# Attention chain on one core: where the shift rows are split and moved, and how long a projection holds its PSUM bank

## The chip, the cores and the metric

The kernel runs on one core of a Trainium2 chip. The metric is the device time of one execution in microseconds, the median of several runs. Times of single instructions come from one execution that the hardware profiler recorded.

## The reference

The input x has 16 sequences of 512 tokens with 256 features. Four residual blocks follow each other, each of the form x = x + attention(layernorm(x)), with 16 heads of 16 features:

```python
x = x + _L0_attn_a_ref(_layernorm(x, axis=-1), ...)   # causal, with biases
x = x + _L0_ffn_ref(_layernorm(x, axis=-1), ...)      # split: two classes of tokens
x = x + _L0_attn_b_ref(_layernorm(x, axis=-1), ...)   # rotary embedding
x = x + _L0_ffn_ref(_layernorm(x, axis=-1), ...)      # split again
```

The split block computes for each token the mean cosine between its query heads and a guide vector, scales it over all tokens to 0..1, and calls a token positive above 0.9. Each token attends only to tokens of its own class and to the first five tokens of its sequence; those five take the mean of both attentions. All arithmetic of the reference is fp32.

## The kernel before

**Stages, batches, slots.** The four blocks are stages 0 to 3 (causal, split, rotary, split). A stage runs over 16 batches (one sequence each), a batch over 16 slots. Slots are written out by hand for each engine; the engines run in order and meet only at semaphores (`Count` computes the value that each step waits for). Stages 1 and 2 are joined, since the rotary block doesn't need the classes; between stages 0 and 1, and between 2 and 3, all drains, because the classes need the extremes over all tokens.

**Scores in two forms.** For each head, q and k are split into bf16 parts stacked on 96 partitions (`q_stack`, `k_stack`; two more rows for masks). `max_tiles` (L1207, L1210) makes scores for the row maximum: four tiles of 128 queries a slot, in two PSUM banks in turn, six heads ahead. VectorE reduces each to a negated maximum (`maximum`, L887, into `neg_max`). `scores_t` (L1238, L1241) makes the transposed scores whose exponentials ScalarE takes (L1073); there the negated maximum must already be in the product. It comes in as two more rows of `q_stack`, from SHIFT on, against ones in `k_stack`: a high bf16 part and the remainder. `output_sums` (L1259) multiplies the exponentials with the values, fp32.

**The way of the shift rows.** For a group of four heads (g = 0 to 3) and four tiles, `neg_max` has 16 columns, in two buffers by group. PE transposes them in fp32 to 16 partitions x 128 (turn "sh", L1307). VectorE casts to bf16 (L926) and subtracts (L928) into `shift_rows`. ScalarE's queue issues two DMAs, one for each row of `q_stack` (L1094). The first `scores_t` of the group, at slot 4g, waits for both. Group g + 1's turn "sh" stands in slot 4g + 2; group 0 of the next batch in slot 14.

**Turns.** Everything but scores and sums shares one PSUM bank, `turn_ps`. Each use is a turn: PE fills the bank, ScalarE or VectorE drains it and increments `turn_free`, and PE may start the next turn. The tables `TURNS_FIRST` (stage 0) and `TURNS_LATER` say which turns stand in place 0 and place 1 of each slot. The order on PE within a slot is: four scores_t matmul pairs, scores tiles 0 and 1, turns of place 0, output sums, scores tiles 2 and 3, turns of place 1. On VectorE the turns of place 0 come after the maximum of tile 1, those of place 1 after that of tile 3. On ScalarE the turns of a place come after the exponential of that place, and the shift DMAs of a slot after those of place 1.

The turns, by name: xt/nx transposed normalised input, qk/nq projections (0 and 1 are q, 2 and 3 are k) of stage 0's own input and of the next stage's, v/nv values, sim and simt similarity, ex, xo, xs the five special queries, og and ot the transposed output, out the output projection. Each drained q or k projection goes to `qk_f` (fp32), and unless rotary is to come, to the high part in `parts`; q of a split stage is also squared. GpSimd then makes the middle and low parts. SyncE's queue stores parts and values to HBM and loads them for the batch that follows.

**Norm statistics.** `NXT_STATS_AT` says at which (slot, tile) VectorE takes the statistics of the batch before, after its turn "out"; GpSimd makes the deviation, and VectorE normalises from slot 8 on.

Of the kernel before, what the change touches and what calls it, by code (L numbers as in the profile page):

```python
# [24 lines left out]
ALU = mybir.AluOpType  # L25
# [46 lines left out]
    2: ([("sh", 0, 1)], [("qk", 2, 0)]),  # L72
# [10 lines left out]
    14: ([("sh", 1, 0)], [("nv", -1, 1)]),  # L83
# [3 lines left out]
    2: ([("sh", 0, 1)], []),  # L87
# [3 lines left out]
    6: ([("sh", 0, 2)], [("out", -1, 1)]),  # L91
    7: ([("og", 0, 0)], [("xo", 0, 0)]),
    9: ([("nx", -1, 0)], [("nx", -1, 1)]),
    10: ([("sh", 0, 3)], [("nq", -1, 2)]),
# [3 lines left out]
    14: ([("sh", 1, 0)], [("nv", -1, 1)]),  # L98
# [6 lines left out]
NXT_STATS_AT = {(6, 0): 0, (6, 2): 1, (7, 0): 2, (7, 1): 3, (7, 2): T}  # L105
# [172 lines left out]
def hybrid_blocks(nc, x_in, w, consts, out):  # L278
    ctx = ExitStack()
    with ctx:  # L280
# [59 lines left out]
        neg_max = sb("neg_max", [P, 2, G, T])  # L340
        shift_rows = sb("shift_rows", [G * T, 2, P], BF16)
# [28 lines left out]

        class_t = cls[:, 0:2, :].bitcast(BF16)
# [17 lines left out]

        def is_projected(s, n, k):  # L390

            return k == "qk" or (k == "nq" and next_split(Batch(s, n).s))

        projected = Count(sem("projected"), steps_of(
            lambda s, b: [t for t in turn_steps(s, b) if is_projected(s, b + t[0], t[1][0])],
            lambda s: [t for t in turn_args[1](s) if is_projected(s, t[0], t[1][0])],
            lambda s: [t for t in finish_turns(s) if is_projected(s, NB - 1, t[0])]))

# [29 lines left out]
        shift_in = Count(sem("shift_in"), steps_of(*shift_args), 2 * 16)  # L428
# [269 lines left out]
        def _(pool):  # L698
# [11 lines left out]
            def prepare(B, f, side):  # L710
# [102 lines left out]
        def _(dve):  # L813
# [63 lines left out]
            def maximum(B, h, t):  # L877
                kind = STAGES[B.s]

                g = h // G  # L880
                if h % G == 0 and t == 0 and (g >= 2 or not B.first):

                    turn_full.wait(dve, B + (0 if g >= 2 else -1), "sh", (g - 2) % NG)
# [3 lines left out]
                nc.vector.tensor_reduce(neg_max[:, g % 2, h % G, t:t + 1], bank[:, 0:n], AX.X, ALU.max,  # L887
                                        negate=True).then_inc(max_done.sem, 1)

# [114 lines left out]
            def first(B):  # L1004
# [9 lines left out]
                for h in range(AHEAD):  # L1014
                    for t in range(T):
                        maximum(B, h, t)
                    if h == G:
                        take_turn(B, "sh", 0)
# [447 lines left out]
```

## Time and profile before

| | |
|---|---|
| median of 3 runs | 4659.86 us (4656.82 to 4660.36) |
| profiled execution | 4656.82 us, of which 4655.0 are its span |
| PE busy (matmuls) | 4350.4 us, 93% |
| VectorE (DVE) busy | 3066.8 us, 66% |
| ScalarE (ACT) busy | 2503.3 us, 54% |
| GpSimd (POOL) busy | 1657.1 us, 36% |
| granted clock of PE over the span | 0.978 |
| chain that ended last | PE 69%, VectorE 19%, DMA 5%, issue 4% |

A busy share is a mean over stages. Where PE is busy nearly all the time, the time of a slot is what PE's own instructions take, plus any moment at which it waits. PE waits rather rarely, so the list of its waits is short, and the timeline shows where a wait would arise if something came later. The ends of matmuls are modelled; the starts of successive matmuls tell more than their durations.

### The profile page before, as it was taken

How to read it: one execution, taken by the hardware profiler on the slowest of the kernel's cores; microseconds unless marked ns; L12 is line 12 of the kernel's file. 1: busy time of each engine (PE TensorE's matmuls, PEld its weight loads, DVE VectorE, ACT ScalarE, POOL GpSimd, SP SyncE). 2: the span in 40 equal slices, each digit the busy share in tenths (PEclk: the TensorE clock that was granted, in tenths of full speed). 3: DMA queues.
4: the chain of work that ended last, by engine and by line, in shares of the span. 5: the costliest groups of instructions: out<-in, count | busy, mean ns of one | idle time of the engine just before them, and what ended most of it. 6: DMA issues, size and time to landing. Idle time of an engine off the chain costs nothing.

```text
span 4655.0 us, 70408 instructions
## 1 busy us (share of the span) xinstructions
PE 4350.4 (93%) x26116; PEld 1909.3 (41%) x26116; DVE 3066.8 (66%) x6320; ACT 2503.3 (54%) x3362; POOL 1657.1 (36%) x922
## 2 busy tenths in 40 slices
PE   4999999999969999999999999999999699999999
PEld 2555555555523444444443333333333233333333
DVE  4655555555447777776777676766766388888886
ACT  1454555555425555555555655565556265566565
POOL 2364655555422435445445333243343300000000
PEclk8999999999979999999999999999999699999999
DMA  4454545454323343343343343342433233333331
GB/s 129 137 158 129 166 128 171 137 164 134 117 79 90 111 122 105 108 133 101 106 137 99 114 126 106 104 128 88 126 111 99 84 87 92 91 88 91 92 92 36
DMA packets 310085, 525.38 MB, mean 113 GB/s; under 512 B 66029, under 2 KB 243953, under 8 KB 293361
## 3 DMA queue, kind: packets, MB, share of 16 engines
q1 hardware_dynamic: 259568, 485.19, 35.9%
q10 hardware_dynamic: 50176, 35.69, 2.4%
q8 instruction: 209, 3.42, 0.3%
q14 instruction: 132, 1.07, 0.1%
HBM read 317.10 MB, written 201.46 MB: 111 GB/s over the span
## 4 chain that ended last, share of the span: by engine, by line
PE 69%; DVE 19%; DMA 5%; issue 4%; ACT 2%; POOL 1%; ACTq 0%; DVEq 0%; POOLq 0%; SPq 0%
PE o_ps L1259 14%; PE scores L1207 14%; DVE neg_max L887 13%; PE scores_t L1238 11%; PE turn_ps L1289 10%; PE turn_ps L1336 5%; PE turn_ps L1296 5%; PE turn_ps L1265 5%; DMA q_stack<-shift_rows 5%; PE turn_ps L1301 1%; DVE xn L853 1%; PE scores L1210 1%; PE scores_t L1241 1%; DVE bn L835 1%; DVE shift_rows L928 1%
## 5 line engine op out<-in xcount | busy, mean ns | idle before, releaser
L887 DVE TENSOR_REDUCE neg_max<-scores 128x1 f32<-128x512 f32 (+3 forms) x4096 | 2453.5, 633 | 1194.4 <-PE scores L1207 732.9
L1073 ACT ACTIVATE probs<-scores_t 128x1024 f32<-128x1024 f32 (+2 forms) x2048 | 1851.1, 943 | 1206.7 <-PE scores_t L1238 899.6
L1207 PE MATMUL scores<-k_stack,q_stack 98*128 98x512 bf16 (+4 forms) x4096 | 1286.7, 369 | 107.1 <-DVE neg_max L887 55.4
L1238 PE MATMUL scores_t<-q_stack,k_stack 100*128 100x512 bf16 (+3 forms) x4096 | 1028.1, 362 | 62.0 <-DMA q_stack<-shift_rows 60.8
L1259 PE MATMUL o_ps<-probs,values 128*32 128x512 f32 (+1 forms) x8192 | 1011.8, 566 | 0.0
L1207 PEld LDWEIGHTS scores<-k_stack,q_stack 96*128 96x128 bf16 (+1 forms) x4096 | 358.2, 97 | 1308.0 <-DVE neg_max L887 1056.0
L1238 PEld LDWEIGHTS scores_t<-q_stack,k_stack 100*128 100x128 bf16 x4096 | 389.7, 98 | 523.1 <-issue 111.4
L738 POOL TENSOR_TENSOR parts<-qk_f,parts 128x1024 bf16<-128x1024 f32 x128 | 272.9, 2132 | 544.5 <-ACT parts L1119 521.0
L758 POOL TENSOR_TENSOR sim_inv<-sim_parts,minus_half 128x64 f32<-128x64 f32 x32 | 337.7, 10552 | 204.1 <-DVE sim_parts L961 204.1
L751 POOL TENSOR_TENSOR x_res<-x_res,o_bias_s 128x1024 f32<-128x1024 f32 x32 | 76.0, 2375 | 924.1 <-DMA x_res<-x_after 924.1
L706 POOL TENSOR_SCALAR var_eps<-mean_var 128x4 f32<-128x4 f32 x64 | 14.7, 230 | 936.6 <-DVE mean_var L842 936.6
L1115 ACT ACTIVATE qk_f<-turn_ps 128x512 f32<-128x512 f32 x192 | 114.6, 597 | 313.8 <-PE turn_ps L1289 313.7
L740 POOL TENSOR_TENSOR rest<-qk_f,parts 128x1024 f32<-128x1024 f32 x128 | 273.1, 2133 | 10.0
L742 POOL TENSOR_TENSOR parts<-rest,parts 128x1024 bf16<-128x1024 f32 x128 | 272.6, 2130 | 10.0
L1259 PEld LDWEIGHTS o_ps<-probs,values 128*32 128x32 f32 x8192 | 161.7, 108 | 269.4 <-issue 178.5
L1210 PE MATMUL scores<-causal_qk,ident_b 128*128 128x128 bf16 x1024 | 218.1, 223 | 0.0
L1241 PE MATMUL scores_t<-causal_kq,ident_b 128*128 128x128 bf16 x1024 | 192.9, 220 | 0.0
L726 POOL TENSOR_TENSOR rest<-qk_f,sin_t 128x1024 f32<-128x1024 f32 x32 | 75.7, 2365 | 273.4 <-ACT qk_f L1115 271.1
L1080 ACT COPY out_sums<-o_ps 128x512 f32<-128x512 f32 x256 | 151.0, 590 | 33.9 <-PE o_ps L1259 33.9
L952 DVE TENSOR_TENSOR x_res<-turn_ps,x_res 128x512 f32<-128x512 f32 x128 | 88.5, 691 | 113.6 <-PE turn_ps L1336 113.6
L1265 PE MATMUL turn_ps<-ident,out_sums 128*128 128x128 f32 x1024 | 155.7, 274 | 3.0 <-ACT out_sums L1080 2.1
L1127 ACT COPY v_stage<-turn_ps 128x256 f32<-128x256 f32 x192 | 62.1, 375 | 169.7 <-PE turn_ps L1296 169.7
(114 smaller groups left out, 4066.7 us busy)
## 6 DMA issues: line engine op xcount, KB each, us to landing
q_stack<-q_parts SPq DMA_DIRECT2D x1536, 64.0 KB, 2.7
values<-v_stage SPq DMA_DIRECT2D x64, 1024.0 KB, 4.0
values<-values SPq DMA_DIRECT2D x64, 1024.0 KB, 6.2
k_parts<-parts SPq DMA_DIRECT2D x192, 256.0 KB, 2.7
q_parts<-parts SPq DMA_DIRECT2D x192, 256.0 KB, 4.2
k_stack<-k_parts SPq DMA_DIRECT2D x256, 192.0 KB, 3.2
k_stack<-k_parts SPq DMA_DIRECT2D x256, 128.0 KB, 3.2
x_after<-x_res ACTq DMA_DIRECT2D x48, 512.0 KB, 2.9
```

Of the source, the lines that this page charges most:

```text
L738: last = nc.gpsimd.tensor_tensor(middle, x, high, ALU.subtract)
L740: last = nc.gpsimd.tensor_tensor(rest[:, :, :], x, high, ALU.subtract)
L742: last = nc.gpsimd.tensor_tensor(low, rest[:, :, :], middle, ALU.subtract)
L758: nc.gpsimd.tensor_tensor(sim_inv[:, :], sim_parts[:, 1, :], minus_half[:, :], ALU.pow).then_inc(sim_pow.sem, 1)
L887: nc.vector.tensor_reduce(neg_max[:, g % 2, h % G, t:t + 1], bank[:, 0:n], AX.X, ALU.max, negate=True).then_inc(max_done.sem, 1)
L1073: nc.scalar.activation(probs[c][:, h % G, 0:n], st[i][:, 0:n], ACT.Exp).then_inc(exp_done.sem, 1)
L1207: last = nc.tensor.matmul(bank[:, 0:n], q[0:r, h, t * P:(t + 1) * P], k[0:r, h, 0:n], start=True, stop=kind != CAUSAL)
L1210: last = nc.tensor.matmul(bank[:, t * P:(t + 1) * P], ident_b[:, :], causal_qk[:, :], start=False, stop=True)
L1238: last = nc.tensor.matmul(st[i][:, off:off + L - q0], k[0:ROWS, h, kt * P:(kt + 1) * P], q[0:ROWS, h, q0:L], start=True, stop=kind != CAUSAL)
L1259: last = nc.tensor.matmul(o_ps[VW * h:VW * (h + 1), q0:L], values[B.n % 2][:, kt, G * g + h, :], probs[kt // 2][:, h, off:off + L - q0], s ...
L1265: last = nc.tensor.transpose(turn_ps[:, t * P:(t + 1) * P], tile(t), ident[:, :])
L1289: last = nc.tensor.matmul(turn_ps[:, :], weight[:, kt, m * P:(m + 1) * P], xn_t[:, kt, :], start=kt == 0, stop=kt == KT - 1)
```

## The change

**Shift rows.** VectorE splits before the transposition: once the last maximum of a group is done, a new step `shift` casts the 16 columns of `neg_max` (now one buffer) and subtracts, into `shift_parts` (128 x 2 x 16, bf16). PE transposes these 32 columns in bf16, VectorE copies the 32 partitions to `shift_rows`, and one DMA writes both rows of `q_stack`.

**Places.** The turn "sh" moves from place 0 to place 1 of its slots; what stood in place 1 (qk 0, out 1, nq 2, nv 1) moves to place 0. The shift DMA is issued in the slot after, behind the exponential and the turns of place 0. The norm statistics 2, 3 and the aggregation come half a slot or a slot earlier.

**Projections.** ScalarE makes the high part and the square from PSUM, not from `qk_f`, and increments `turn_free` after the last of these passes. The semaphore `projected` goes.

**Class rows.** `class_t` gets a tile of its own.

```diff
 TURNS_FIRST = {
-    2: ([("sh", 0, 1)], [("qk", 2, 0)]),
+    2: ([("qk", 2, 0)], [("sh", 0, 1)]),
...
-    6: ([("sh", 0, 2)], [("out", -1, 1)]),
+    6: ([("out", -1, 1)], [("sh", 0, 2)]),
...
-    10: ([("sh", 0, 3)], [("nq", -1, 2)]),
+    10: ([("nq", -1, 2)], [("sh", 0, 3)]),
...
-    14: ([("sh", 1, 0)], [("nv", -1, 1)]),
+    14: ([("nv", -1, 1)], [("sh", 1, 0)]),
...
-NXT_STATS_AT = {(6, 0): 0, (6, 2): 1, (7, 0): 2, (7, 1): 3, (7, 2): T}
+NXT_STATS_AT = {(6, 0): 0, (6, 2): 1, (6, 3): 2, (7, 0): 3, (7, 1): T}
...
-        neg_max = sb("neg_max", [P, 2, G, T])
-        shift_rows = sb("shift_rows", [G * T, 2, P], BF16)
+        neg_max = sb("neg_max", [P, G, T])
+        shift_parts = sb("shift_parts", [P, 2, G * T], BF16)
+        shift_rows = sb("shift_rows", [2 * G * T, P], BF16)
...
-                if kind_of(B, f) == ROTARY:
-                    turn_free.wait(pool, B, FRONT[f][1], a + 1)
-                else:
-                    projected.wait(pool, B, FRONT[f][1], a + 1)
+                turn_free.wait(pool, B, FRONT[f][1], a + 1)
...
+            def shift(B, g):
+
+                dve.wait_ge(max_done.sem, max_done.after(B, G * g + G - 1, T - 1))
+
+                if g or not B.first:
+                    turn_full.wait(dve, B + (0 if g else -1), "sh", (g - 1) % NG)
+                nm = neg_max[:, :, :].rearrange("p h t -> p (h t)")
+                nc.vector.tensor_copy(shift_parts[:, 0, :], nm).then_inc(shift_high.sem, 1)
+                dve.wait_ge(shift_high.sem, shift_high.after(B, g))
+                nc.vector.tensor_tensor(shift_parts[:, 1, :], nm, shift_parts[:, 0, :],
+                                        ALU.subtract).then_inc(shift_ready.sem, 1)
...
-                    rows = turn_ps[0:G * T, 0:P]
-                    nc.vector.tensor_copy(shift_rows[:, 0, :], rows).then_inc(shift_high.sem, 1)
-                    dve.wait_ge(shift_high.sem, shift_high.after(B, i))
-                    nc.vector.tensor_tensor(shift_rows[:, 1, :], rows, shift_rows[:, 0, :],
-                                            ALU.subtract).then_inc(turn_free.sem, 1)
+                    nc.vector.tensor_copy(shift_rows[:, :], turn_b[0:2 * G * T, :]).then_inc(turn_free.sem, 1)
...
+                        if t == T - 1 and m and m[1] % G == G - 1:
+                            shift(B + m[0], m[1] // G)
...
-                for a in range(2):
-                    act.dma_start(q_stack[B.n % 2][SHIFT + a:SHIFT + a + 1, G * g:G * g + G, :],
-                                  shift_rows[:, a, :]).then_inc(shift_in.sem, 16)
+                act.dma_start(q_stack[B.n % 2][SHIFT:SHIFT + 2, G * g:G * g + G, :],
+                              shift_rows[:, :]).then_inc(shift_in.sem, 16)
...
-                        nc.scalar.activation(qk_f[:, i, :], turn_ps[:, :], ACT.Copy, scale=scale).then_inc(turn_free.sem, 1)
+                        project = lambda dst: nc.scalar.activation(dst, turn_ps[:, :], ACT.Copy, scale=scale)
+                    last = project(qk_f[:, i, :])
                     if kind != ROTARY:
-
-                        act.wait_ge(turn_free.sem, turn_free.after(B, k, i))
-                        last = nc.scalar.copy(parts[:, i, 0, :], qk_f[:, i, :])
-                        if kind == SPLIT and i < 2:
-                            last = nc.scalar.activation(q_square[:, i, :], qk_f[:, i, :], ACT.Square)
-                        last.then_inc(projected.sem, 1)
+                        last = project(parts[:, i, 0, :])
+                    if kind == SPLIT and i < 2:
+                        last = nc.scalar.activation(q_square[:, i, :], turn_ps[:, :], ACT.Square, scale=scale)
+                    last.then_inc(turn_free.sem, 1)
...
-                        if place:
-                            for k, o, i in turns_of(B.s, B.n, slot, 0):
+                        if not place:
+
+                            for k, o, i in turns_of(B.s, B.n, slot - 1, 1):
                                 if k == "sh":
                                     shift_dma(B + o, i)
...
                 elif k == "sh":
-                    last = nc.tensor.transpose(turn_ps[0:G * T, 0:P],
-                                               neg_max[:, i % 2, :, :].rearrange("p h t -> p (h t)"), ident[:, :])
+                    last = nc.tensor.transpose(turn_b[0:2 * G * T, :],
+                                               shift_parts[:, :, :].rearrange("p a c -> p (a c)"), ident_b[:, :])
```

## Rows read from the trace of the kernel before

**Rows 1.** Windows of the second stage: busy us by engine, PE clock, DMA.

```profile
1706.90:1862.00 155.10, 151.26 (x889) 64.16 (x886) 112.49 (x219) 87.87 (x111) 69.99 (x40) 1.00 0.41 119
```

**Rows 2.** Waits: who waited for what, us, times, longest.

```profile
PEld scores_t L1238 <- DMA q_stack<-shift_rows: 91.8, 78, 3.8
...
PE scores_t L1238 <- DMA q_stack<-shift_rows: 60.8, 48, 3.6
```

**Rows 3.** Timeline, rotary stage, slot 12: start, us, engine, line, operation.

```profile
3097.89 1.06 PE L1259 MATMUL o_ps<-probs,values 128*32 128x512 f32 x8
3098.00 0.60 ACT L1115 ACTIVATE qk_f<-turn_ps 128x512 f32<-128x512 f32 x1 [0.85 <-PE turn_ps L1289]
...
3098.63 0.62 ACT L1119 CAST parts<-qk_f 128x512 bf16<-128x512 f32 x1
...
3099.15 0.63 ACT L1121 ACTIVATE x_both<-qk_f 128x512 f32<-128x512 f32 x1
...
3099.33 1.88 PE L1289 MATMUL turn_ps<-xn_t,wq_split 128*128 128x512 f32 x4
...
3101.05 1.03 PE L1238 MATMUL scores_t<-q_stack,k_stack 100*128 100x512 bf16 x4
...
3102.35 1.89 PE L1296 MATMUL turn_ps<-wv_split,xn_t 128*128 128x256 f32 x8
```

**Rows 4.** Timeline of the causal stage, slots 1 and 12.

```profile
561.64 0.43 PE L1259 MATMUL o_ps<-probs,values 128*32 128x128 f32 x8
...
562.51 1.96 PE L1289 MATMUL turn_ps<-xn_t,wk_causal 128*128 128x512 f32 x4
...
610.71 0.64 PE L1259 MATMUL o_ps<-probs,values 128*32 128x256 f32 x8
...
611.79 1.93 PE L1289 MATMUL turn_ps<-xn_t,wq_split 128*128 128x512 f32 x4
```

**Rows 5.** Timeline of the rotary stage, slot 15 and the group after it.

```profile
3112.58 1.03 PE L1238 MATMUL scores_t<-q_stack,k_stack 100*128 100x512 bf16 x4
...
3112.79 0.51 ACTq L1094 DMA_DIRECT2D q_stack<-shift_rows  x1
...
3113.33 0.61 ACTq L1094 DMA_DIRECT2D q_stack<-shift_rows  x1
...
3113.45 0.34 SPq L631 DMA_DIRECT2D values<-v_stage  x1
...
3113.88 0.60 PE L1265 MATMUL turn_ps<-ident,out_sums 128*128 128x128 f32 x4
...
3117.67 0.60 PE L1238 MATMUL scores_t<-q_stack,k_stack 100*128 100x512 bf16 x2 [1.18 <-DMA q_stack<-shift_rows]
```

**Rows 6.** Timeline of the last stage, slots 12 and 13, which have no turn.

```profile
4102.24 0.60 PE L1207 MATMUL scores<-k_stack,q_stack 98*128 98x512 bf16 x2
...
4102.67 2.59 DVE L887 TENSOR_REDUCE neg_max<-scores 128x1 f32<-128x512 f32 x4 [0.51 <-PE scores L1207]
4102.69 1.03 PE L1238 MATMUL scores_t<-q_stack,k_stack 100*128 100x512 bf16 x4
...
4103.55 0.85 PE L1207 MATMUL scores<-k_stack,q_stack 98*128 98x512 bf16 x2
```

**Rows 7.** Groups of instructions by shape: busy us, mean ns, idle before.

```profile
L928 DVE TENSOR_TENSOR shift_rows<-turn_ps,shift_rows 16x128 bf16<-16x128 f32 x256 | 71.3, 279 | 8.7
...
L955 DVE COPY cls<-turn_ps 128x128 bf16<-128x128 bf16 x2 | 0.5, 225 | 1.1 <-PE turn_ps L1312 1.1
```

**Rows 8.** Sources L1094, then L631, their DMAs from issue to landing.

```profile
DMA to landing us min/median/max: 1.6/1.8/6.2
...
DMA to landing us min/median/max: 3.9/4.0/6.3
```

**Rows 9.** Timeline of the second stage, slot 15.

```profile
1834.54 1.42 SPq L626 DMA_DIRECT2D k_parts<-parts  x3
```

**Rows 10.** Timeline of the second stage, slot 6.

```profile
1794.44 1.59 PEld L1336 LDWEIGHTS turn_ps<-wo_split,att_t 128*128 128x128 f32 x8 [0.40 <-DVE shift_rows L928]
```

More of the change, by code:

```diff
@@ L86 @@
 TURNS_LATER = {
-    2: ([("sh", 0, 1)], []),
+    2: ([], [("sh", 0, 1)]),
     3: ([("og", -1, 3)], [("xs", -1, 0)]),
@@ L90 @@
     5: ([("ex", 0, 0)], [("out", -1, 0)]),
-    6: ([("sh", 0, 2)], [("out", -1, 1)]),
+    6: ([("out", -1, 1)], [("sh", 0, 2)]),
     7: ([("og", 0, 0)], [("xo", 0, 0)]),
     9: ([("nx", -1, 0)], [("nx", -1, 1)]),
-    10: ([("sh", 0, 3)], [("nq", -1, 2)]),
+    10: ([("nq", -1, 2)], [("sh", 0, 3)]),
     11: ([("og", 0, 1)], [("nq", -1, 3)]),
@@ L388, in hybrid_blocks @@
         turn_free = Count(sem("turn_free"), steps_of(*turn_args))
[L390 to L397, printed above, removed]
         def max_steps(s, b):
@@ L427, in hybrid_blocks @@
         shift_high = Count(sem("shift_high"), steps_of(*shift_args))
-        shift_in = Count(sem("shift_in"), steps_of(*shift_args), 2 * 16)
+        shift_ready = Count(sem("shift_ready"), steps_of(*shift_args))
+        shift_in = Count(sem("shift_in"), steps_of(*shift_args), 16)
         def front_steps(s, b):
@@ L878, in maximum @@
                 kind = STAGES[B.s]
-                g = h // G
-                if h % G == 0 and t == 0 and (g >= 2 or not B.first):
-                    turn_full.wait(dve, B + (0 if g >= 2 else -1), "sh", (g - 2) % NG)
+                if h % G == 0 and t == 0 and (h or not B.first):
+                    shift_ready.wait(dve, B + (0 if h else -1), (h // G - 1) % NG)
                 dve.wait_ge(sm_full.sem, sm_full.after(B, h, t))
@@ L886, in maximum @@
                 bank = sm[sm_full.position(B, h, t) % 2]
-                nc.vector.tensor_reduce(neg_max[:, g % 2, h % G, t:t + 1], bank[:, 0:n], AX.X, ALU.max,
+                nc.vector.tensor_reduce(neg_max[:, h % G, t:t + 1], bank[:, 0:n], AX.X, ALU.max,
                                         negate=True).then_inc(max_done.sem, 1)
+            def shift(B, g):
[7 more added lines that the diff above has]
+                                        ALU.subtract).then_inc(shift_ready.sem, 1)
             def extra_max(B):
@@ L1016, in first @@
                         maximum(B, h, t)
+                    if h == G - 1:
+                        shift(B, 0)
                     if h == G:
@@ L1111, in take_turn @@
                         bias = q_bias[:, i:i + 1] if i < 2 else qk_bias[:, i:i + 1]
[L1112 to L1115 removed]
+                        project = lambda dst: nc.scalar.activation(dst, turn_ps[:, :], ACT.Identity, bias=bias, scale=scale)
+                    else:
+                        project = lambda dst: nc.scalar.activation(dst, turn_ps[:, :], ACT.Copy, scale=scale)
+                    last = project(qk_f[:, i, :])
                     if kind != ROTARY:
[L1118 to L1122 removed]
+                        last = project(parts[:, i, 0, :])
+                    if kind == SPLIT and i < 2:
+                        last = nc.scalar.activation(q_square[:, i, :], turn_ps[:, :], ACT.Square, scale=scale)
+                    last.then_inc(turn_free.sem, 1)
                 elif k == "nv":
@@ L1271, in turn @@
                 elif k == "sh":
-                    pe.wait_ge(max_done.sem, max_done.after(B, G * i + G - 1, T - 1))
-                elif k == "sim":
-                    pe.wait_ge(projected.sem, projected.after(B, "nq", 1))
+                    pe.wait_ge(shift_ready.sem, shift_ready.after(B, i))
                 elif k == "cls":
```

6 lines of the change are left out of this document (2 added, 4 removed).

## The prediction

> **What bounds the kernel now.** I began with the busy shares by stage. In a stretch of the second stage the PE (TensorE) is busy for 151 of 155 us at full granted clock, VectorE for 112, ScalarE for 88 [rows 1]. So only two things count: what PE does, and what PE waits for. The list of waits names the latter. PE waits 60.8 us in all for the DMA that puts the two shift rows into q_stack, in 48 places, and the weight loads (PEld) behind the same wait show 91.8 us [rows 2]. Almost all of it lies in groups 0 and 1 of the causal and of the rotary stage. Then I read the timeline at three places, slot by slot, since each turn in the single bank `turn_ps` must be drained before the next may start. A slot is about 4.5 us, 16 to a batch. I write t for the moment at which the first scores_t matmul of a slot starts.
>
> **Step 1, the projections hold the bank longer.** Before, ScalarE frees `turn_ps` after one pass; the bf16 copy and the square read SBUF. Afterwards two passes (three for q of a split stage) read the bank before `turn_free`. At the q turns of slot 12 in the rotary stage PE goes over to the output sums at 3097.89, ScalarE drains the turn at 3098.00, 3098.63 and 3099.15, and PE starts the next turn at 3099.33, 1.44 us after the end of the last one [rows 3]. The third pass followed the second, on which it doesn't wait, by 0.52 us at a duration of 0.62. With the wait between first and second gone I take 0.52 for both steps: passes at 3098.00, 3098.52 and 3099.04, the last 0.62 long, the bank free at 3099.67, next turn at about 3099.73. That is 0.4 us late. The next one (nq 1, then nv 0) now leaves only 3102.35 - 3101.05 = 1.30 us [rows 3], ScalarE starts 0.20 after its end and needs 1.66 and 0.06: 0.6 us late. After a k turn with two passes it is about 0.06. So 1.06 us in each of 15 bodies: 16 us. In the causal stage the output sums between the turns are shorter: 611.79 - 610.71 = 1.08 us for nq [rows 4], hence 0.78 + 0.56 + 0.06 = 1.4 us, times 15, is 21 us. Its own projections, two passes at 0.69 (step 0.59, by the same 0.10 of overlap), leave 562.51 - 561.64 = 0.87 us from qk 2 to qk 3 [rows 4]; ScalarE starts 0.11 after the end, so the bank is free at 1.39 and the turn starts at 1.44: 0.57 late. From qk 3 to qk 0, which moves from place 1 to place 0 of slot 2, some 1.03 us are left and 1.54 needed: 0.51; before the turn of slot 4 another 0.07. Together 1.15 us, times 14, is 16 us. Step 1 costs **53 us**. Bounds: 40 if the passes also start sooner, 65 without any overlap. Nothing on PE covers it: these slots have no other wait. What ScalarE does next (the exponentials) has slack.
>
> **Step 2, start and the two stage ends.** There the turns follow each other with nothing between. A first k turn adds some 0.7 us before GpSimd can begin; at a stage end nq 0 (1.2) and nq 2 (0.6) stand before the similarity that the classes wait for. 0.7 + 2 x 1.8 = **4 us** (0 to 8).
>
> **Step 3, the shift DMA is issued later.** This is the part with both signs. Before, VectorE casts and subtracts after the transposition in place 0 of slot 4g-2 and ScalarE issues two DMAs in place 1; for group 0 at 0.2 us after t of slot 15, ScalarE having waited for the nv turn (3112.79 and 3113.33, t = 3112.58) [rows 5]. In the new order the transposition stands in place 1, right before t of slot 4g-1. VectorE gets to its copy when the last two maxima are done. In stage 4 scores matmuls at 4102.24 give two of the four maxima that start at 4102.67 and take 2.59 in all, so two end at 4103.96, 1.27 after t = 4102.69 [rows 6]. Add 0.22 for the copy (the nearest row is the 128x128 bf16 copy of 225 ns [rows 7]) and it is ready at t + 1.5, later than the exponential in front of the DMA. So the one DMA goes at t + 1.5 instead of t + 0.2 to 0.9 (slots 15, 3 and 11) or t - 1.9 (slot 7). It lands 1.6 us after its issue at best [rows 8]; the two took 0.6 + 1.6. Uncontended it is in at t + 3.1, and the slots 7 and 11 are 3.3 to 5.1 us long: no wait. For groups 0 and 1 there is contention:
> - group 0, causal and rotary: the second DMA landed 4.8 us after the first issue, with the 1 MB store of v_stage begun at 3113.45 [rows 5] that takes 4.0 [rows 8]. PE waited until 3117.67 [rows 5]. The nv 1 turn moves ahead by half a slot, so that store starts about 1.6 us sooner, before the shift DMA. I take the group's start at t + 4.55 and t + 4.75 against 3117.67 - 3112.58 = 5.1: -8 and -5 us over 15 batches each.
> - group 0, second stage: slot 15 is 3.3 us long there, from t = 1834.39 to 1837.70, nearly without a wait today. The stores of k_parts start at t + 0.15 [rows 9] and that of v follows. Landing at about t + 4.5: +1.2 x 15 = +18 us.
> - group 0, last stage: loads of k_stack start at t + 1.06, now ahead of the shift DMA. t + 4.2 against 3.5: +10 us.
> - group 1: contended by loads, 1.5 us more; rotary t + 4.7 against 4.1, +10; last stage +2; causal 0.
>
> Sum of step 3: **+27 us**. Bounds: every landing free of contention takes the present wait away (-61 to -92); every one behind all stores and loads, +77.
>
> **Step 4, a light place 1 stops covering VectorE.** Where slot 4g-2 had a 1.8 us projection or output turn in place 1, the maxima of its tiles 2 and 3 were hidden. Now they aren't: the second scores matmul of slot 4g-1 must wait for the last maximum, as in the turnless slots of stage 4, where the pair of scores matmuls takes 0.85 instead of 0.60 [rows 6]. Then the og turn waits for the copy. In split and rotary stages the old order had its own wait: in slot 6, the turn's weights waited until 1794.44 for VectorE's subtraction [rows 10], and the turn began 1.02 us after the third scores matmul, where 0.44 (3098.89 to 3099.33) is usual. I put the two against each other. In the causal stage there was none, because og could start 0.58 + 0.36 us after t; it will start 0.49 us late, by the same count. Group 0 hides it in its DMA wait, group 1 half: 2.5 x 16 x 0.49 = **20 us** (0 to 35).
>
> **Step 5, the split ahead of the transposition.** VectorE's work per group stays: the subtraction of 279 ns [rows 7] and a cast of about as much go, a cast and a subtraction on 128x16 (no more than 279 each, since their free size is an eighth; I take 165 each) and a copy of 220 come. But 0.4 us of it now stand behind the last maximum of slots 1, 5, 9 and 13; where no turn follows (6 slots x 16 batches) I take 0.06 us of it as lost: **6 us** (0 to 23). The same work in single-buffered `neg_max` adds no wait, since VectorE itself is in order.
>
> **Step 6, PE.** An fp32 transposition of 16 columns becomes a bf16 one of 32. Four fp32 transpositions of 128 columns take 0.60 [rows 5], at most 0.15 each. I take a third of it away: 256 x 0.05 = **-13 us** (0 to -38, all of it).
>
> **Step 7, norm statistics half a slot sooner.** VectorE idles little for rstd; I take 0.1 us for 47 batches, **-5 us** (-19 to 0). The class tile of its own costs nothing.
>
> The sum is 53 + 4 + 27 + 20 + 6 - 13 - 5 = +92 us. Against the profiled execution, 4656.8 (span 4655.0), it is 4749; the median of the runs is 3 us higher, so 4752. I forecast 4750.
>
> **Rivals.**
> - *The longer hold is hidden.* If the passes over PSUM overlap more than 0.10 us, or PE's weight load for the next turn is ahead, step 1 falls. Against it: PE starts each next turn now on time with 0.5 us to spare, never with 1.6. Without step 1: 4697.
> - *The shift DMA lands behind all that the queues hold.* For it: the second DMA of group 0 landed only as the v store ended [rows 5, 8]. Then causal and rotary land at t + 5.4 (0.8 x 30 = 24 us more), the second stage at t + 5.6 (17), the last 0.6 later (9): 4802. The Trainium skill (DMA: Bandwidth & Descriptors, "Queues, rings and completion order") says that a semaphore increment lands only after every earlier write of that DMA engine, across queues; by that rule an earlier v store would hold the shift rows for certain, and the sum would be this rival's 4802. The trace's landing with the v store agrees with it.
> - *Faster: the landing is free.* Place: slots 15 and 3. If v_stage is stored before the shift DMA comes and one DMA of 32 rows slips through at 1.6 us, all the present wait goes. Price: 60.8 us by PE's row, 91.8 by that of the weight loads [rows 2]. With the larger 4752 - 27 - 92 = 4633; it decides once more than 75 us go. Against it: loads at slot 3 go on as before.
>
> **How the numbers follow.** The forecast 0.60, the hidden hold 0.10, the late landing 0.20, the free landing 0.10 (0.07 faster, 0.03 no change). A change within 0.2% is what a measurement can't tell from none. The range reaches from the hidden hold to the late landing, 4695 to 4805, which leaves out the free landing and the outer edge of the late one. Faster 0.07, the same 0.05 (0.02 of them from a hidden hold with a better landing), slower 0.88.
>
> **What would show it.** New PE waits of 0.4 to 0.8 us at the turns of slots 12 and 13, released by ScalarE; none would refute step 1. The DMA issue at t + 1.5, and the wait for q_stack<-shift_rows 60 to 120 us in all, with new waits in group 0 of the second and last stage. In the causal stage og turns released by VectorE's copy. The forecast is wrong if PE's wait for the shift rows falls, or if PE fills these gaps with work that I counted as serial.

## The result, and the profile after

The changed kernel takes 4775.8 us (median of 4 runs, 4757.3 to 4808.2), the kernel before 4658.3 (4 runs). The ratio is 1.027, 95% interval 1.0207 to 1.0333: slower by 96 to 155 us where 92 were forecast. The profiled execution took 4780.0, with a span of 4778.2 against 4655.0, so 123 us are there to be found in the two traces. The granted clock over the span is 0.977 against 0.978, which is worth some 8 us (2.3% of 4778 against 2.2% of 4655). VectorE is busy 94 us longer, PE 37.

The waits of the changed kernel (who waited for what: us, times, longest) answer to [rows 2]:

```profile
PEld scores_t L1235 <- DMA q_stack<-shift_rows: 145.0, 109, 3.4
PE scores_t L1235 <- DMA q_stack<-shift_rows: 105.6, 97, 2.8
PE turn_ps L1284 <- ACT parts L1110: 21.1, 34, 1.4
PE turn_ps L1284 <- ACT x_both L1117: 12.0, 18, 1.7
PE turn_ps L1291 <- ACT x_both L1117: 11.9, 30, 0.8
```

The wait for the shift rows rose from 60.8 to 105.6 us, and PE now waits for ScalarE at the projections. The second kind is seen in the rotary stage, slots 12 and 13, beside [rows 3]:

```profile
3058.21 1.03 PE L1235 MATMUL scores_t<-q_stack,k_stack 100*128 100x512 bf16 x4
...
3059.55 0.30 PEld L1284 LDWEIGHTS turn_ps<-xn_t,wq_split 128*128 128x128 f32 x2 [0.37 <-ACT parts L1112]
3059.55 1.99 PE L1284 MATMUL turn_ps<-xn_t,wq_split 128*128 128x512 f32 x4
...
3061.47 1.07 PE L1256 MATMUL o_ps<-probs,values 128*32 128x512 f32 x8
3061.57 0.60 ACT L1112 ACTIVATE qk_f<-turn_ps 128x512 f32<-128x512 f32 x1 [1.16 <-PE turn_ps L1284]
...
3062.07 0.59 ACT L1112 ACTIVATE parts<-turn_ps 128x512 bf16<-128x512 f32 x1
...
3062.54 0.61 ACT L1117 ACTIVATE x_both<-turn_ps 128x512 f32<-128x512 f32 x1
...
3063.20 1.98 PE L1284 MATMUL turn_ps<-xn_t,wq_split 128*128 128x512 f32 x4
...
3065.02 1.03 PE L1235 MATMUL scores_t<-q_stack,k_stack 100*128 100x512 bf16 x4
...
3066.85 0.48 PE L1291 MATMUL turn_ps<-wv_split,xn_t 128*128 128x256 f32 x1 [0.37 <-ACT x_both L1117]
```

The three passes start 0.50 and 0.47 us apart (0.52 was taken), the next turn begins 1.73 us after the output sums instead of 1.44, and the v turn 1.83 after t instead of 1.30. So the wait is 0.29 and 0.53 us, less than the 0.4 and 0.6 forecast. Yet the slot lasts 6.81 us, 0.54 more than before. The rest is in the weight loads (PEld). The same turn in the kernel before:

```profile
2952.32 0.41 PEld L1289 LDWEIGHTS turn_ps<-xn_t,wq_split 128*128 128x128 f32 x2
...
2952.53 1.88 PE L1289 MATMUL turn_ps<-xn_t,wq_split 128*128 128x512 f32 x4
...
2954.34 1.07 PE L1259 MATMUL o_ps<-probs,values 128*32 128x512 f32 x8
```

There the first weights were loaded 0.21 us ahead of the product. In the changed kernel the load waits for the bank and starts with the product, and from the start of the turn to the output sums it is 1.92 us instead of 1.81. Each late turn pays 0.11 us a second time, also the one at 3059.55 that seems to start on time.

Group 0 of the rotary stage, beside [rows 5]:

```profile
3076.06 0.34 SPq L623 DMA_DIRECT2D values<-v_stage  x1
...
3076.44 2.78 SPq L618 DMA_DIRECT2D q_parts<-parts  x3
...
3076.98 1.04 PE L1235 MATMUL scores_t<-q_stack,k_stack 100*128 100x512 bf16 x4
...
3077.91 0.20 DVE L924 COPY shift_rows<-turn_ps 32x128 bf16<-32x128 bf16 x1
...
3078.15 0.62 ACTq L1092 DMA_DIRECT2D q_stack<-shift_rows  x1
...
3078.29 0.60 PE L1262 MATMUL turn_ps<-ident,out_sums 128*128 128x128 f32 x4
...
3081.74 1.04 PE L1235 MATMUL scores_t<-q_stack,k_stack 100*128 100x512 bf16 x4 [0.85 <-DMA q_stack<-shift_rows]
```

The DMA goes out at t + 1.17, and the group starts at t + 4.76 (t + 4.75 was forecast). The og turn at 3078.29 isn't released by the copy. The v store went out 2.09 us ahead of the shift DMA, and by its 4.0 us [rows 8] it was in at about 3080.06. The group still waited until 3081.74, with the stores of q_parts (from 3076.44) under way as well. So the v store alone doesn't set the landing here, and no run takes the q_parts stores away.

The groups by shape that answer to [rows 7] (busy us, mean ns | idle before):

```profile
L884 DVE CAST shift_parts<-neg_max 128x16 bf16<-128x16 f32 x256 | 109.9, 429 | 8.9
L886 DVE TENSOR_TENSOR shift_parts<-neg_max,shift_parts 128x16 bf16<-128x16 f32 x256 | 60.3, 236 | 8.8
L924 DVE COPY shift_rows<-turn_ps 32x128 bf16<-32x128 bf16 x256 | 51.7, 202 | 7.1 <-PE turn_ps L1302 7.1
```

Three instructions cost 867 ns a group where I reckoned 165 + 165 + 220 = 550. The cast alone is at 429 ns, though its median is 175 and its longest 2078. The timeline of the second stage shows a long one:

```profile
1835.47 2.13 POOL L729 TENSOR_TENSOR rest<-qk_f,parts 128x1024 f32<-128x1024 f32 x1
...
1836.70 0.93 DVE L884 CAST shift_parts<-neg_max 128x16 bf16<-128x16 f32 x1
...
1837.66 0.18 DVE L886 TENSOR_TENSOR shift_parts<-neg_max,shift_parts 128x16 bf16<-128x16 f32 x1
```

The cast ends at 1837.63, when GpSimd's operation of 2.13 us ends (1837.60). That is a lock between the two engines, not work: each of the 58 casts of over 0.3 us in this trace ends within 0.04 us of the end of a GpSimd operation. The Trainium skill (SBUF — State Buffer, "SBUF: two separate sides") says that VectorE and GpSimd share a port pair as an exclusive lock for a whole instruction, and that VectorE wants it when it runs in a two-port mode or, against a GpSimd operation that reads SBUF, when it reads two SBUF inputs. The trace agrees with the lock: 0.93 us here, up to 2.08. The mode of the cast is not in the trace.

**Where the 123 us sit.** The starts of the first scores_t of each slot, after minus before, summed over the 16 batches of a stage in the two profiled executions (the clearest slots; us):

| stage | whole | largest slots |
|---|---|---|
| causal | +41 | 12: +12.6, 2: +9.8, 13: +9.1, 1: +8.0, 7: +5.5, 15: -7.8 |
| second | +62 | 15: +19.5, 2: +18.9, 7: +18.6, 3: +9.2, 6: -5.6 |
| rotary | +4 | 13: +9.8, 12: +8.8, 2: +7.7, 7: +6.6, 8: -10.5, 6: -8.5 |
| last | +18 | 15: +13.8, 10: +6.4, 14: +5.2 |

PE's wait for the shift rows (the rows of 60.8 and 105.6 us) falls on the groups so: causal, group 0 from 27.5 to 17.8 and group 1 from 8.2 to 9.3; second stage, group 0 from 0.3 to 16.6, group 1 from 0 to 8.7, group 2 from 0 to 12.0; rotary, group 0 from 16.9 to 14.2 and group 1 from 7.3 to 6.6; last stage, group 0 from 0.5 to 15.2 and group 1 from 0 to 4.1.

In the second stage the granted clock does matter. From its first scores_t to its last it is 0.98 against 0.99, and PE's busy time there is 1097.7 us against 1084.6 for the same instructions. So some 13 of that stage's 62 us are PE running slower, not PE waiting. Experiment 6 shows where such stretches come from.

### The profile page after: what moved, and what is told of

Same layout as the page of the kernel before. It is cut to its first block, busy times and chain, and to the rows that moved or that the text cites. A ratio compares the mean times of both kernels' runs of the same rounds, so it can differ in the third digit from the quotient of the medians.

```text
span 4778.2 us, 70632 instructions
## 1 busy us (share of the span) xinstructions
PE 4387.7 (92%) x26116; PEld 1884.1 (39%) x26116; DVE 3161.1 (66%) x6576; ACT 2505.7 (52%) x3362; POOL 1656.3 (35%) x922
## 3 DMA queue, kind: packets, MB, share of 16 engines
q10 hardware_dynamic: 42496, 35.66, 2.3%
## 4 chain that ended last, share of the span: by engine, by line
PE 70%; DVE 13%; DMA 8%; ACT 4%; issue 4%; POOL 1%; ACTq 0%; SPq 0%; POOLq 0%; DVEq 0%
PE o_ps L1256 15%; PE scores L1204 15%; PE scores_t L1235 11%; PE turn_ps L1284 10%; DVE neg_max L874 9%; DMA q_stack<-shift_rows 8%; PE turn_ps L1331 5%; PE turn_ps L1291 5%; PE turn_ps L1262 4%; PE turn_ps L1296 1%; DVE xn L842 1%; ACT probs L1072 1%; DVE bn L824 1%; PE scores L1207 1%; PE scores_t L1238 1%
## 5 line engine op out<-in xcount | busy, mean ns | idle before, releaser
L1072 ACT ACTIVATE probs<-scores_t 128x1024 f32<-128x1024 f32 (+2 forms) x2048 | 1890.4, 946 | 1325.4 <-PE scores_t L1235 924.8
L1235 PE MATMUL scores_t<-q_stack,k_stack 100*128 100x512 bf16 (+3 forms) x4096 | 1035.8, 364 | 106.4 <-DMA q_stack<-shift_rows 105.6
L1235 PEld LDWEIGHTS scores_t<-q_stack,k_stack 100*128 100x128 bf16 x4096 | 373.1, 98 | 536.8 <-DMA q_stack<-shift_rows 145.0
L1284 PE MATMUL turn_ps<-xn_t,wq_split 128*128 128x512 f32 x256 | 134.0, 648 | 15.7 <-ACT x_both L1117 12.0
```

Of the source, the lines that this page charges most:

```text
L1072: nc.scalar.activation(probs[c][:, h % G, 0:n], st[i][:, 0:n], ACT.Exp).then_inc(exp_done.sem, 1)
L1235: last = nc.tensor.matmul(st[i][:, off:off + L - q0], k[0:ROWS, h, kt * P:(kt + 1) * P], q[0:ROWS, h, q0:L], start=True, stop=kind != CAUSAL)
L1284: last = nc.tensor.matmul(turn_ps[:, :], weight[:, kt, m * P:(m + 1) * P], xn_t[:, kt, :], start=kt == 0, stop=kt == KT - 1)
```

## The experiments

Each was compared with runs of the kernel before on the same chip: 4645.9 us for the first four, 4653.8 for the next four, 4654.9 for the three after, 4652.4 for the last.

**1. The longer hold alone.** The kernel before, with all passes of a projection over PSUM:

```diff
-                        nc.scalar.activation(qk_f[:, i, :], turn_ps[:, :], ACT.Copy, scale=scale).then_inc(turn_free.sem, 1)
+                        project = lambda dst: nc.scalar.activation(dst, turn_ps[:, :], ACT.Copy, scale=scale)
+                    last = project(qk_f[:, i, :])
                     if kind != ROTARY:
...
-                        last = nc.scalar.copy(parts[:, i, 0, :], qk_f[:, i, :])
...
+                        last = project(parts[:, i, 0, :])
+                    if kind == SPLIT and i < 2:
+                        last = nc.scalar.activation(q_square[:, i, :], turn_ps[:, :], ACT.Square, scale=scale)
+                    last.then_inc(turn_free.sem, 1)
```

> The kernel before, with one part of the change: ScalarE makes the high part and the square from PSUM and frees the bank after the last pass; the semaphore projected goes. Places, shift rows and DMAs are those of before. My theory (step 1 of the prediction): PE starts its turns in slots 12 and 13 of the causal and the rotary stage, and in slots 1 and 2 of the causal stage, 0.4 to 0.8 us later: 53 us, and 4 us at the start and the stage ends, so about 4715 us against 4658. Rival (the hold is hidden): within 0.2% of before.

Measured: 4735.5 us, 1.0188 (1.0169 to 1.0207), so 79 to 96 us slower; the span is 74.6 longer. Its waits are those of the changed kernel:

```profile
PE turn_ps L1273 <- ACT parts L1100: 14.2, 20, 1.4
PE turn_ps L1273 <- ACT x_both L1107: 12.0, 18, 1.7
PE turn_ps L1280 <- ACT x_both L1107: 11.9, 30, 0.8
```

Slots 1 and 2 of the causal stage are 16.1 us longer in all, its slots 11 to 13 28.9, slots 12 and 13 of the rotary stage 18.5; slots 4 to 10 of every stage are as long as before (but for 1.7 and -1.9 in slot 4). The mechanism is shown, place by place. The hidden hold (4697 in all) falls.

**2. The changed kernel with the short hold.** The edit of experiment 1 taken out of the changed kernel; `projected` and its waits come back.

> The changed kernel, but with the projections of before (one pass over PSUM, then the bank is free, the rest from SBUF). Theory: the 57 us of step 1 come off the changed kernel's 4776, about 4720, and the waits of slots 12 and 13 are gone. Rival (waits don't add, since a wait removed here comes back as a longer wait for the shift rows at slots 0 and 4): less than half comes off, 4750 or more.

Measured: 4713.7 us, 1.0148 (1.0118 to 1.0179), with a span of 4708.9. The hold is worth 69 us of span in this order, so the two halves of the change add up. What is left is 54 us, of which 36.6 are PE's wait for the shift rows (97.4 against 60.8). The sooner norm statistics are still in this kernel.

**3. The split ahead of the transposition, at the old places.** The kernel before with `shift`, `shift_parts` and the single DMA; tables, issue point, statistics and projections as before.

> The kernel before, with one part of the change: VectorE splits the maxima before the transposition (cast and subtraction on 128x16), PE transposes 32 columns in bf16, one DMA writes both rows. The turn stays in place 0, the DMA is issued in place 1 of the same slot, projections and norm statistics as before. Theory A (what the trace after shows): the cast on 128x16 takes 175 ns where GpSimd is idle and up to 1.9 us where one of its long operations runs, in the second and the third stage above all, so VectorE's maxima and the transposition come late: 15 to 40 us slower than before, with casts of over 1 us in group 0. Theory B (step 5 and 6 of the prediction): 6 us against 13 us, no difference within 0.3%.

Measured: 4608.7 us, 0.9916 (0.9892 to 0.9939): faster by 28 to 50 us, and both theories missed it. PE waits for the shift rows 1.2 us in all. Instead it waits for VectorE:

```profile
PE turn_ps L1317 <- DVE shift_parts L898: 54.7, 38, 2.1
```

In the slots: causal 15 -28.7 and 3 -10.0, rotary 15 -19.3 and 3 -9.5, but second stage 2 +26.4 and 14 +30.6. So the split costs what step 5 did not see, and something else pays for it. The timeline of slot 15 of the rotary stage shows what:

```profile
2952.62 1.03 PE L1248 MATMUL scores_t<-q_stack,k_stack 100*128 100x512 bf16 x4
...
2952.83 0.62 ACTq L1104 DMA_DIRECT2D q_stack<-shift_rows  x1
...
2953.50 0.34 SPq L632 DMA_DIRECT2D values<-v_stage  x1
...
2956.37 0.38 PE L1248 MATMUL scores_t<-q_stack,k_stack 100*128 100x512 bf16 x1
```

The issue is at t + 0.21 as before, but the landing comes 1.94 us after it (median over the stage) instead of 4.83.

**4. The new places alone.** The kernel before with the changed tables, the late issue and the sooner statistics, but the old `sh` turn and its two DMAs.

> The kernel before, with one part of the change: the turn sh in place 1, the shift DMAs issued in the slot after, the norm statistics sooner. The split stays after the transposition, two DMAs. Theory (steps 3 and 4): +45 us or a little more, since here two DMAs and two operations of VectorE follow the transposition, so the last landing is some 0.9 us later than in the changed kernel: 4700 to 4760, with PE's wait for the shift rows at 100 us or over. Rival: the slots have room for the later issue, as slots 7 and 11 do, and the time stays within 0.2%.

Measured: 5054.4 us, 1.0872 (1.0847 to 1.0896), some 300 us above what was expected:

```profile
PE scores_t L1239 <- DMA q_stack<-shift_rows: 273.4, 135, 5.3
...
PE turn_ps L1266 <- DVE shift_rows L928: 49.0, 233, 0.3
```

Issued behind the v store, two DMAs land 4.6 to 5.0 us after the first issue at group 0 of the first three stages. Here the og turns do wait for VectorE, 0.2 us each. The cast and the subtraction on the way to the DMA are longer than the one copy, and issue is at t + 1.5 to 2.0. The waits don't add up to the time: PE's wait for the shift rows is 213 us longer than before and its wait for VectorE's subtraction is 49, while the span is 395 us longer. Most of the rest goes with the clock. PE's busy time for the same instructions is 4494.6 us against 4350.4, and the granted clock over the span is 0.953 against 0.978.

**5. The cast as a reduction.** To see whether the lock at the cast is what costs, the changed kernel with another instruction for it:

```diff
-                nc.vector.tensor_copy(shift_parts[:, 0, :], nm).then_inc(shift_high.sem, 1)
+                nc.vector.tensor_reduce(shift_parts[:, 0, :], nm.unsqueeze(2), AX.X, ALU.max).then_inc(shift_high.sem, 1)
```

> The changed kernel, but VectorE's cast of the maxima is a reduction over one element instead of a copy (the same numbers). Theory (GpSimd holds the copy up): the copy took 175 ns, but up to 1.9 us in the groups where GpSimd is in a long operation, 65 us over its plain time in all. A reduction reads one tensor through one port and doesn't wait: no instance over 0.3 us, slots 2 of the second stage shorter, 15 to 40 us off the changed kernel's 4776. The subtraction has two operands in SBUF and may still be held. Rival (the long instances come from something else on VectorE, its own writes for instance): the reduction is as long in the same groups and the time stays within 0.3%.

Measured: 4807.1 us, 1.0331 (1.0313 to 1.0350): no gain, where 15 to 40 us were expected.

```profile
L884 DVE TENSOR_REDUCE shift_parts<-neg_max 128x16 bf16<-128x16 f32 x256 | 43.5, 170 | 8.9
...
L886 DVE TENSOR_TENSOR shift_parts<-neg_max,shift_parts 128x16 bf16<-128x16 f32 x256 | 113.9, 445 | 8.8
```

The reduction is never held (at most 171 ns). But the subtraction behind it, with two SBUF inputs, now meets GpSimd's operation itself: its mean goes from 236 to 445 ns. So the lock is shown. The gain was not to be had, since the wait only moved by one instruction.

**6. Two DMAs in the changed kernel.** One DMA for each row again:

```diff
+                for a in range(2):
+                    act.dma_start(q_stack[B.n % 2][SHIFT + a:SHIFT + a + 1, G * g:G * g + G, :],
+                                  shift_rows[G * T * a:G * T * (a + 1), :]).then_inc(shift_in.sem, 16)
```

> The changed kernel, but each row of q_stack is written by a DMA of its own, 16 partitions each, as before. Theory: in the run with the new places and two DMAs PE waited 273 us for the shift rows, in the changed kernel 106, and the second DMA is what lands late behind the stores and loads. With two DMAs issued at t + 1.0 to 1.6 the wait goes to 200 us or more, and the time to 4850 to 4930. Rival (the new order of VectorE's work, ready 0.4 us sooner, makes the difference): about 0.6 us more in each group that waits now, 100 groups, 60 us at most: 4780 to 4840.

Measured: 5024.8 us, 1.0798 (1.0782 to 1.0814).

```profile
PE scores_t L1236 <- DMA q_stack<-shift_rows: 265.6, 135, 4.7
```

That is some 100 us over the upper bound of what was expected, and the waits alone don't explain it. Without the single DMA the changed kernel is 249 us slower (246 in span). PE's wait for the shift rows rises by 160 us, and its busy time, with the same instructions, by 98.5 (4486.2 against 4387.7), at a granted clock of 0.957 over the span against 0.977. The lower clock comes with the long waits. Here are two stretches of the second stage (busy us by engine, PE clock, DMA) and PE's groups of matmuls in them:

```profile
1758.00:1761.00 3.00, 0.01 (x1) 0.00 (x0) 1.69 (x3) 0.14 (x1) 2.92 (x3) 1.00 0.80 328
1761.00:1764.00 3.00, 2.80 (x10) 0.93 (x14) 0.52 (x1) 1.80 (x2) 2.86 (x3) 0.55 0.02 5
...
1761.20 1.81 PE L1236 MATMUL scores_t<-q_stack,k_stack 100*128 100x512 bf16 x4 [3.19 <-DMA q_stack<-shift_rows]
...
1765.68 1.03 PE L1236 MATMUL scores_t<-q_stack,k_stack 100*128 100x512 bf16 x4
```

PE stood idle for 3.19 us at full clock. Then the clock fell to its half level (0.5, 1.2 GHz instead of 2.4), and the four matmuls took 1.81 us where the next four took 1.03. Of the 31 longest of the 135 waits (3 us or more) 30 have such a stretch beside them; of the 32 shortest (under 1 us), two have. So a long wait of PE costs more than its own length. The single DMA is the largest gain in the change. The new places and the late issue eat it: with them experiment 2 takes 105 us more than experiment 3.

**7. Issue the shift DMAs first.** Nothing of the change: in the kernel before, ScalarE issues the shift DMAs of a slot ahead of the turns of place 1, not behind them.

```diff
+                        if place:
+                            for k, o, i in turns_of(B.s, B.n, slot, 0):
+                                if k == "sh":
+                                    shift_dma(B + o, i)
                         for k, o, i in turns_of(B.s, B.n, slot, place):
...
-                        if place:
-                            for k, o, i in turns_of(B.s, B.n, slot, 0):
-                                if k == "sh":
-                                    shift_dma(B + o, i)
```

> The kernel before, with one change of order on ScalarE's queue: in the slot of the turn sh the two shift DMAs are issued after the exponential of place 1 and ahead of that place's turn, instead of behind it. Theory: the DMAs of groups 0 and 3 (and 1 in the causal stage) then don't wait for PE's turn in place 1, go 1.5 us or more sooner, ahead of the store of v_stage, and PE's wait for the shift rows falls from 61 us to under 20: 40 to 60 us faster than before. Rival (the landing is bound by the loads, not by the moment of issue): no change, within 0.3%.

Measured: 4580.4 us, 0.9841 (0.9824 to 0.9857), faster by 66 to 82 us. The wait for the shift rows, then the timeline of slots 14 and 15 of the rotary stage:

```profile
PE scores_t L1238 <- DMA q_stack<-shift_rows: 9.5, 12, 1.5
...
2912.74 1.15 ACTq L1094 DMA_DIRECT2D q_stack<-shift_rows  x2
...
2914.59 1.03 PE L1238 MATMUL scores_t<-q_stack,k_stack 100*128 100x512 bf16 x4
2914.79 0.65 ACT L1127 COPY v_stage<-turn_ps 128x256 f32<-128x256 f32 x2 [2.65 <-PE turn_ps L1296]
```

The DMAs go at t - 1.85 instead of t + 0.21. Before, they stood in ScalarE's queue behind a copy for which ScalarE itself waited 2.65 us on PE. The gain is more than the 40 to 60 us expected.

**8. Experiment 3 with the reduction as its cast.**

> The run e3 (old places and projections, split before the transposition, one DMA; 4609 us against 4646) with the cast as a reduction over one element. Theory (GpSimd holds the copy up): e3 lost 26 us in slots 2 and 31 us in slots 14 of the second stage to long casts and subtractions; without the long casts 20 to 50 us faster than e3: 4560 to 4590. Rival: as e3, within 0.3%.

Measured: 4596.7 us, 0.9877 (0.9862 to 0.9892). The subtraction is at 431 ns, at most 2120, and PE still waits 43.6 us for it; its interval and that of experiment 3 touch. That is the rival's outcome, not the 20 to 50 us of the theory.

**9. Experiment 3 with two DMAs.** This asks whether the sooner landing comes from the number of DMAs or from the order of the split.

> The run e3 (split before the transposition, old places, old projections) but with a DMA for each of the two rows, 16 partitions each, as before. Theory: e3's gain in slots 15 and 3 (59 us in the causal and the rotary stage) is the second DMA that no longer is late; with it back, group 0 lands at t + 5.0 again, and the time is 50 to 75 us over e3's 4609: 4655 to 4685. Rival (the split ahead of the transposition made the rows ready sooner): as e3, within 0.5%.

Measured: 4716.9 us, 1.0131 (1.0091 to 1.0170), 108 us over experiment 3 (100 by the ratios, as the two were compared with different runs of the kernel before) and outside what was expected. PE's wait for the shift rows is 97.0 us again. Slot 15 of the rotary stage:

```profile
3055.19 0.51 ACTq L1105 DMA_DIRECT2D q_stack<-shift_rows  x1
...
3055.73 0.61 ACTq L1105 DMA_DIRECT2D q_stack<-shift_rows  x1
3055.85 0.34 SPq L632 DMA_DIRECT2D values<-v_stage  x1
...
3060.05 0.39 PE L1249 MATMUL scores_t<-q_stack,k_stack 100*128 100x512 bf16 x1 [1.16 <-DMA q_stack<-shift_rows]
```

The landing is at 4.82 us again. The first DMA is issued where experiment 3 has its only one. The second is still being issued (until 3056.34) when the v store goes out at 3055.85, and both rows are in at 3060.01 by the median landing, where the store of 4.0 us [rows 8] would end at 3059.85. In experiment 3 the issue ends 0.05 us ahead of the store. Two things differ between the experiments, the number of DMAs and the form of each (see the last section), and the stores of q_parts follow the v store at once in both. No run takes these apart.

**10. Experiments 7 and 8 together.**

> The run e8 (split first with a reduction as the cast, one DMA, old places) with the DMA issued ahead of the turn of place 1, as in e7. Theory: e8 had hardly any wait for the shift rows left, so the sooner issue brings less than 10 us: 4585 to 4600, slower than e7's 4580, since the subtraction is still held by GpSimd in the second stage. Rival: both gains add, 4550 or less.

Measured: 4600.3 us, 0.9884 (0.9850 to 0.9917). The two ways to free the landing don't add up: once it is free, only the split's cost is left (PE waits 45.8 us for the subtraction).

**11. The sooner norm statistics alone.** The one changed line of `NXT_STATS_AT` in the kernel before.

> The kernel before with one part of the change: the norm statistics 2, 3 and the aggregation half a slot sooner. Theory (step 7): 5 us faster at best, within 0.3% of before. Rival: VectorE is the bound in slots 7 and 8 of the second and the third stage, and a statistic moved ahead of slot 7 takes 0.4 us off each of 31 batches or more, 12 to 20 us faster.

Measured: 4637.4 us (10 runs), 0.9962 (0.9948 to 0.9976): 11 to 24 us faster, by the size the rival. In the profile it is slot 8 of the rotary stage, where the normalisation starts, 11.2 us shorter in all; the second stage, which the rival named too, is as long as before.

**12. Experiments 7 and 11 together.**

> The kernel before with the two edits that made it faster: the shift DMAs ahead of place 1's turn (e7, 74 us faster) and the sooner norm statistics (e11, 18 us faster). Theory: they act in different slots (15 and 3 against 6 to 8) and add, 4550 to 4575. Rival: what one gives is taken back at the waits of the other, 4575 or more.

Measured: 4573.9 us (4565.9 to 4578.3), 0.9828 (0.9807 to 0.9849). It has the lowest time of all, 78 us under the kernel before and some 200 under the changed one, but its interval overlaps that of experiment 7.

## Why the prediction was right, and where it was not

The forecast was 4750, the range 4695 to 4805, and slower had 0.88. The measured median of 4776 lies in the range, 26 over the forecast. The direction and the two largest terms hold; several sizes don't, and errors of both signs met in the sum. The hold cost about 70 us where steps 1 and 2 had 57, the shift DMA's wait 45 where step 3 had 27, and steps 4 and 5 together more than their 26, while the statistics gave back 18 and not 5. That the sum still lies within 5 us of the lower end of what was measured (96 to 155) is partly luck.

- **Step 1, the hold (+53), with step 2 (+4).** Shown by experiments 1 and 2, and too small: 75 and 69 us of span. The causal stage's own projections cost 16.1 us in slots 1 and 2, just the 16 reckoned. So do those for nq: slots 12 and 13 cost 21.7 us in the causal stage and 18.5 in the rotary one, where 21 and 16 were reckoned. But they come out by two errors that offset each other: the waits are shorter than forecast, and the weight load that no longer runs ahead (0.11 us a turn) had no term. What the forecast lacks is 7.3 us in slot 11 of experiment 1, and in the changed kernel 6.7 us in slots 3 and 4 of the causal stage by experiment 2, where step 1 had 0.07 us a batch. Step 2 I can't settle: the end of the causal stage (85.8 us from its last slot to the next stage's first) was 91.0 in experiment 1, but also 91.6 in experiment 7, which doesn't touch it.
- **Step 3, the shift DMA (+27).** The row went from 60.8 to 105.6 us, inside the 60 to 120 forecast, so the term is +45. Group 0 came out nearly as reckoned: +16 in the second stage (18 forecast), -10 causal (-8), -3 rotary (-5), +15 in the last (10). The step failed at "the slots 7 and 11 are 3.3 to 5.1 us long: no wait": group 2 of the second stage lands 3.3 us (median) after an issue at t + 1.5, not 1.6, and costs 12.0 us. Group 1 of that stage, which had no term, costs 8.7; group 1 of the rotary stage, priced at +10, nothing. The issue came at t + 0.8 to 1.5, mostly sooner than the 1.5 taken, since the two maxima were done sooner. And an undisturbed landing takes 1.93 us, not 1.6.
- **Step 4, the light place 1 (+20).** One of its waits didn't come, and its size isn't known apart from step 5's. No og turn is released by the copy in the changed kernel; experiment 4 has that wait, at 0.2 us a turn, because there cast and subtraction stand before it. Slots 7 and 11 of the causal stage are 5.5 and 1.9 us longer. In the rotary stage slot 6 gives back 8.5 and slot 7 takes 6.6, which bears out that the two orders weigh the same there.
- **Step 5, the split (+6).** The step that failed in kind. It priced a cast by its elements, and the cast waits for GpSimd up to 2.1 us: 429 ns instead of 165, and with the subtraction and the copy 81 us more VectorE work than reckoned. What of it reaches the end I read from slots 2 of the second and rotary stages, +18.3 and +10.1 in experiment 2 against before; in experiment 3 it is 57 us in two slots of the second stage. How the 28 us part between this lock and step 4's light place is open: experiment 5 didn't part them, as it moved the lock to the subtraction. An estimate for both steps together: experiment 2 has 54 us over the kernel before, of which 36.6 are the shift rows' wait; with the 18 of the statistics and the 11 of step 6 put back, some 46 us are left, where steps 4 and 5 had 26. About 11 of these are the granted clock (0.976 of 4708.9 us against 0.978 of 4655.0), for which the prediction had no term.
- **Step 6, PE (-13).** The transposition's mean is 231 ns against 275 before: 256 x 0.044 = 11 us of PE time. No run did it alone.
- **Step 7, statistics (-5).** Mis-sized: 11 to 24 us by experiment 11, near its bound of 19.

The rivals: the hidden hold is refuted by experiment 1. The late landing (4802) is half true. Group 0 of the last stage landed at t + 4.6, some 0.3 us later than reckoned, but the rotary one at t + 4.7, not t + 5.4. The Trainium skill (DMA: Bandwidth & Descriptors, "Queues, rings and completion order") says that a semaphore increment lands only after every earlier write of the same DMA engine, across its queues. Experiments 3 and 9 agree for the order of issue: 1.94 us when the DMA was issued whole before the store, 4.82 when its second half wasn't. The free landing didn't happen in the changed kernel, but experiment 7 shows that its price was real: 61 us of wait by PE's row, of which 9.5 stay, and 66 to 82 us of time.

In short, the change holds two larger gains and three losses: the single DMA (249 us, experiment 6, of which some 100 are PE's lower clock after long waits) and the statistics (18), against the late issue behind stores and loads, the hold of the bank (69) and the port at the split.

## What to carry to other kernels

Count a DMA's place in the issue order before its duration. A long wait of TensorE costs its length and then the slower clock behind it (experiment 6), so a forecast from waits alone falls short. A small transfer on which TensorE waits should be issued before the large stores of the same moment, as one DMA, and never behind an instruction that makes its queue wait for another engine. Before a single buffer is held longer, ask of each next user what it loads ahead of time, since the loss is the wait plus the load that is no longer hidden. A tiny VectorE operation next to long GpSimd operations is priced by those, not by its elements.

## What the runs showed of the hardware

- Two small DMAs landed much later than one where the 1 MB store and the q_parts stores are issued meanwhile: 4.82 against 1.94 us at the same place (experiments 9 and 3).
- TensorE's granted clock fell to its half level after long waits (beside 30 of the 31 longest in experiment 6); over the span it was 0.957 there against 0.977 in the changed kernel, and the same matmuls took 98.5 us more.
- The single DMA of two rows differs in form too. ScalarE's DMA queue has 42496 packets in the changed kernel and 50176 before, 30 fewer a group, and the trace records 3 semaphore increments per DMA instead of 16. Its uncontended landing is 1.93 us. Whether its form helps it past the stores, beyond the sooner issue, is open: one DMA with 16 increments wasn't tried.
- A cast of 128x16 takes 175 ns or lasts until GpSimd's operation ends (up to 2.08 us); a reduction over a single element does the same cast in 170 ns whatever GpSimd does; a subtraction of two SBUF tensors is held as well (up to 2.29).
- Three ScalarE passes over one PSUM bank start 0.47 to 0.50 us apart though each lasts 0.60.
